# Routing by struck-out scores, one bank at a time, and row statistics for the layer norms

### What does this kernel compute?

```python
def topk_sparsify(weights, k):                      # k = 4
    topk_vals, topk_idx = jax.lax.top_k(weights, k)
    one_hot_mask = jax.nn.one_hot(topk_idx, N, dtype=weights.dtype)
    sparse = (one_hot_mask * topk_vals[..., jnp.newaxis]).sum(axis=-2)
    return sparse / (sparse.sum(axis=-1, keepdims=True) + 1e-08), topk_idx

logits_fk = einsum('bsd,nd->bsn', x @ W_fk + b_fk, emb_fk_n)    # and the same for rk
w_fk, _ = topk_sparsify(softmax(logits_fk), 4)
w_rk, _ = topk_sparsify(softmax(logits_rk), 4)
h   = einsum('bsnr,bsn->bsr', einsum('bsd,ndr->bsnr', x, f_know), w_fk)
out = einsum('bsnd,bsn->bsd', einsum('bsr,nrd->bsnd', h, r_know), w_rk)
```

### What does the change do?

Route's VectorE work is rewritten: for each bank the top eight values are taken from the raw scores, and the four best are replaced in a copy by a mark (`match_replace`), which is compared to give the chosen ones (`hot`). The place of every neuron, plus 65536 where it was chosen, goes through another top eight (`won`), whose first four values are the places. The softmax sum, the indices and the weights come last. Bank 0 goes first; its striking runs by chunks of 3 tiles as scores arrive. Seven tiles instead of three are scattered inside route.

The layer norms use `bn_stats` and `bn_aggr` per row. The attention's projection weights and bias are loaded in prepare, and the bias is added there. In attend, constants and mixing matrices are loaded on two queues. In slots, TensorE gets 10, 28 and 11 matmuls whose result nobody reads.

```diff
-FIRST_TILES = 3
+FIRST_TILES = 7
...
-def centred(nc, ch, ln_sq, ln_std, h, xc, sq, stats, n=1):
+def row_statistics(nc, ch, ln_var, ln_std, h, bn, stats, n=1):
     v = nc.vector
...
+    rows = h.shape[1]
+    for r in range(rows):
+        ch.mark(v.bn_stats(bn[:, r, :], h[:, r, :]))
+    ch.wait()
+    for r in range(rows):
+        ch.mark(v.bn_aggr(stats[:, 0:2, r], bn[:, r, :]))
+    ch.wait()
+    v.memset(bn[:, 0, 0:1], 0.0).then_inc(ln_var, 1)
     ch.eng.wait_ge(ln_std, n)
     ch.then(v.reciprocal(stats[:, 3], stats[:, 2]))
+
+def scaled_rows(nc, h, out, stats, by):
+    for r in range(h.shape[1]):
+        last = nc.vector.tensor_scalar(out[:, r, :], h[:, r, :], stats[:, 0, r:r + 1], by[:, r:r + 1], ALU.subtract, ALU.mult)
+    return last
...
# prepare, VectorE, ahead of the wait for the gram matrices
+            v.wait_ge(proj_in, 2 * 16)
+            ch.then(op.tensor_tensor(h[:], h[:], projb[:].unsqueeze(1).to_broadcast([HALF, PAIRS, D]), ALU.add))
...
# route, TensorE
+            pe.wait_ge(h_sb, 4)
+            rows_turned(0)
+            pe.wait_ge(w_in, 2 * 16)
+            pe.wait_ge(h_sb, 8)
+            features(0)
+            features(1)
...
+            scores(0, 0)
+            scores(0, 1)
+            rows_turned(1)
+            features(2)
+            features(3)
+            scores(0, 2)
+            scores(0, 3)
...
+            for c in range(CHUNKS):
+                scores(1, c)
+            counts(0)
+            overflow_owners(0)
+            counts(1)
+            overflow_owners(1)
...
# route, VectorE
+            def struck(f, c):
...
+                for i in tiles:
+                    ch.mark(op.max(vals[f][:, i, :], L[f][:, i, :]))
+                ch.wait()
...
+                for i in tiles:
+                    ch.mark(op.match_replace(out=hot[f][:, i, :], in_to_replace=vals[f][:, i, :], in_values=L[f][:, i, :],
+                                             imm_value=STRUCK))
+                ch.wait()
+                three = hot[f][:, TPC * c:TPC * c + TPC, :]
+                ch.then(op.tensor_scalar(three, three, STRUCK, None, ALU.is_equal))
+                for i in tiles:
+                    ch.then(op.tensor_tensor(cum[f][:, i + 1], cum[f][:, i], hot[f][:, i], ALU.add))
...
+            def placed(f):
...
+                for c in range(CHUNKS):
+                    v.wait_ge(r_ps[f], c + 1)
...
+                    ch.then(op.tensor_tensor(three, three, more, ALU.add))
+                    for i in range(TPC * c, TPC * c + TPC):
+                        ch.mark(op.max(won[f][:, i, :], place[f][:, i, :]))
...
+                op.tensor_copy(by_bank(pos, f), at).then_inc(pos_set[f], 1)
...
+            for c in range(CHUNKS):
+                struck(0, c)
+            v.wait_ge(c_in, 4 * 16)
+            placed(0)
+            owners(0)
+            for c in range(CHUNKS):
+                struck(1, c)
+            owners_out(0)
+            placed(1)
+            owners(1)
+            numbered(0)
+            numbered(1)
+            owners_out(1)
+            weighted(0)
+            weighted(1)
...
# slots, TensorE
+            def unread(n):
+                for _ in range(n):
+                    nc.tensor.matmul(bank(4, 128, 128), ident[:], ident[:], start=True, stop=True)
+
+            unread(10)
             pe.wait_ge(q["p_sq"], 1)
...
+            unread(28)
             pe.wait_ge(q["d_nrm"], 1)
...
+            unread(11)
             pe.wait_ge(q["d_sb"], 1)
```

More of the change, by code:

```diff
@@ L832, in pair, with mixing_in @@
             return a[:, :, PAIR * p:PAIR * p + PAIR]
+        def mixing_in(eng, half):
+            for h in range(HEADS_2):
+                g, m = divmod(HEADS_2 * half + h, GH)
+                eng.dma_start(Mbd[HD * h:HD * h + HD, half, :, HD * h:HD * h + HD],
+                              m_dram[B * g:B * g + B, m].rearrange("b a c -> a b c")).then_inc(q["m_in"], 16)
         @block.sync
         def _(sp):
[L836 to L840, removed]
+            mixing_in(sp, 0)
+            for dst, src in ((bncol, "bncol"), (mix, "mix"), (bv, "bv"), (parity, "parity")):
+                sp.dma_start(dst[:], t[src]).then_inc(q["c_in4"], 16)
             sp.wait_ge(q["zeros"], 1)
@@ L1134, in route @@
[L1134 to L1137, removed]
+        beyond, first = sb("beyond", [128, 2 * NEUR]), sb("first", [128, NEUR])
+        banks = range(2)
+        L, hot, mark, place = ([sb(f"{n}{f}", [128, FT, NEUR]) for f in banks] for n in ("L", "hot", "mark", "place"))
@@ new lines, in route @@
+        cum = [sb(f"cum{f}", [128, FT + 1, NEUR]) for f in banks]
+        junk = sb("junk", [128, NEUR])
+        vals, won = ([sb(f"{n}{f}", [128, FT, 8]) for f in banks] for n in ("vals", "won"))
+        idx, widx = ([sb(f"{n}{f}", [128, FT, 8], U32) for f in banks] for n in ("idx", "widx"))
+        idf, widf, posf, tile_f, wv = ([sb(f"{n}{f}", [128, FT, TOPK]) for f in banks]
+                                       for n in ("idf", "widf", "posf", "tile_f", "wv"))
+        same = [sb(f"same{f}", [128, FT, TOPK, TOPK]) for f in banks]
@@ new lines, in route @@
+        top, sums, norm = ([sb(f"{n}{f}", [128, FT]) for f in banks] for n in ("top", "sums", "norm"))
+        cnt, cnti, nbf = ([sb(f"{n}{f}", [128, k], dt) for f in banks] for n, k, dt in
+                          (("cnt", 1, F32), ("cnti", 2, I32), ("nbf", 1, F32)))
+        nbw, start = ([sb(f"{n}{f}", [128, NEUR]) for f in banks] for n in ("nbw", "start"))
+        endc, gt, ef = ([sb(f"{n}{f}", s) for f in banks] for n, s in (("endc", [128, 1]), ("gt", [128, OVERFLOW]), ("ef", [1, OVERFLOW])))
@@ L1162, in _, with rows_turned @@
+            sp.wait_ge(xr_in, 16)
+            sp.wait_ge(h_out, 16)
         @block.tensor
         def _(pe):
-            pe.wait_ge(q["c_in"], 8 * 16)
-            pe.wait_ge(q["set_up"], 1)
+            def rows_turned(part):
+                pe.wait_ge(xn_set, part + 1)
+                for g in range(4 * part, 4 * part + 4):
+                    half, r = g % 2, g // 2
+                    if part:
+                        pe.wait_ge(x_sb, g - 3)
+                    for j in range(4):
+                        last = nc.tensor.transpose(ps[g % 4][0:HALF, HALF * j:HALF * j + HALF],
+                                                   xn[:, 4 * r + j, HALF * half:HALF * half + HALF], ident[0:HALF, 0:HALF])
+                    last.then_inc(x_ps, 1)
@@ new lines, in features, with scores @@
+            def features(c):
+                pe.wait_ge(x_sb, 2 * c + 2)
+                if c >= 2:
+                    pe.wait_ge(f_sb, c - 1)
+                for half in range(2):
+                    last = nc.tensor.matmul(ps[4 + c % 2][:, 0:CHUNK], Wf[:, half, :], xT[:, half, CHUNK * c:CHUNK * c + CHUNK],
+                                            start=(half == 0), stop=(half == 1))
+                last.then_inc(f_ps, 1)
+            def scores(f, c):
+                n = CHUNKS * f + c
+                if f == 0:
+                    pe.wait_ge(f_sb, c + 1)
+                if n >= 2:
+                    pe.wait_ge(l_sb[(n - 2) // CHUNKS], (n - 2) % CHUNKS + 1)
+                for j in range(TPC):
+                    last = nc.tensor.matmul(ps[6 + n % 2][:, NEUR * j:NEUR * j + NEUR],
+                                            fT[64 * f:64 * f + 64, 128 * (TPC * c + j):128 * (TPC * c + j + 1)],
+                                            embT[64 * f:64 * f + 64, :], start=True, stop=True)
+                last.then_inc(l_ps[f], 1)
@@ L1188, in _ @@
[L1188 to L1199, removed]
-                                            fT[64 * f:64 * f + 64, 128 * (4 * n + j):128 * (4 * n + j + 1)],
-                                            embT[64 * f:64 * f + 64, :], start=True, stop=True)
-                last.then_inc(q["l_ps"], 1)
@@ new lines, in deviations, with turned_out, features_out @@
+                nc.scalar.activation(stats[:, 2, rows], stats[:, 1, rows], ACT.Sqrt, bias=eps[0:HALF]).then_inc(ln_std, 1)
+            def turned_out(part):
+                for g in range(4 * part, 4 * part + 4):
+                    half, r = g % 2, g // 2
+                    act.wait_ge(x_ps, g + 1)
+                    nc.scalar.activation(xT[:, half, CHUNK * r:CHUNK * r + CHUNK], ps[g % 4][0:HALF, 0:CHUNK],
+                                         ACT.Copy).then_inc(x_sb, 1)
+            def features_out(c):
+                act.wait_ge(f_ps, c + 1)
+                nc.scalar.activation(fT[:, CHUNK * c:CHUNK * c + CHUNK], ps[4 + c % 2][:, 0:CHUNK], ACT.Identity,
+                                     bias=bf[:]).then_inc(f_sb, 1)
@@ new lines, in _ @@
+            scores_out(0, 0)
+            scores_out(0, 1)
+            turned_out(1)
+            features_out(2)
+            features_out(3)
+            for f in banks:
+                for c in range(CHUNKS):
+                    if (f, c) not in ((0, 0), (0, 1)):
+                        scores_out(f, c)
```

(117 more changed lines are left out.)

312 lines of the change are left out of this document (128 added, 184 removed).

### What does the profiler show before the change?

How to read it: one execution, slowest core, us unless ns; L and a number is a source line. 1 busy time by engine, 2 the same in 40 slices (tenths; PEclk the granted TensorE clock), 3 DMA queues, 4 the chain that set the end, 5 groups by cost and what they waited for, 6 DMA issues and landing times. The chain is left out here.

```text
span 1368.5 us, 17828 instructions
## 1 busy us (share of the span) xinstructions
PE 734.0 (54%) x6919; PEld 463.5 (34%) x6919; DVE 620.3 (45%) x1210; ACT 281.3 (21%) x466; POOL 257.5 (19%) x240
## 2 busy tenths in 40 slices
PE   6954984508999754040049970002781006976663
PEld 2432741306777542030026640001451004632222
DVE  6635449976878654978002211200332535122222
ACT  1211332204766503000013320000220102200000
POOL 4010000001111000205630007774005720000000
PEclk9985996857999966565569995555996556799986
DMA  8031030029200003001869991243992239799993
GB/s 289 1 70 34 1 48 0 0 48 422 101 2 2 2 20 104 0 0 35 313 227 337 297 335 56 81 155 105 385 357 93 72 93 346 287 427 424 429 414 86
DMA packets 111042, 222.36 MB, mean 162 GB/s; under 512 B 32048, under 2 KB 78160, under 8 KB 106352
## 3 DMA queue, kind: packets, MB, share of 16 engines
q1 hardware_dynamic: 75312, 176.80, 35.9%
q10 hardware_dynamic: 27712, 28.45, 6.2%
q0 software_dynamic: 7936, 16.00, 4.1%
HBM read 166.81 MB, written 54.39 MB: 162 GB/s over the span
## 5 line engine op out<-in xcount | busy, mean ns | idle before, releaser
L1549 PE MATMUL psT<-keep_ident,rd_xb 128*128 128x128 f32 (+1 forms) x336 | 62.6, 298 | 234.4 <-DMA rd_xb<-g_slots 141.6
L1675 DVE COPY rd_yb<-psO 128x256 f32<-128x256 f32 (+1 forms) x112 | 55.0, 491 | 250.1 <-PE psO L1587 150.3
L1617 ACT ACTIVATE rd_xT<-psT 128x256 f32<-128x256 f32 (+1 forms) x104 | 48.5, 480 | 423.5 <-PE psT L1549 408.4
L1549 PEld LDWEIGHTS psT<-keep_ident,rd_xb 128*128 128x128 f32 (+1 forms) x336 | 35.2, 140 | 261.0 <-DMA rd_xb<-g_slots 144.4
L1492 POOL DMA_INDIRECT rd_got<-f_slots,keep_pos x48 | 47.0, 979 | 132.7 <-DMA f_slots<-rd_yb 118.4
L1492 POOL DMA_INDIRECT rd_got<-r_slots,keep_pos x48 | 50.6, 1054 | 108.1 <-DMA r_slots<-rd_yb 93.7
L900 PE MATMUL psY<-S,mix 128*96 128x288 f32 x192 | 59.9, 470 | 1.6 <-DVE GX L1021 1.6
L1999 DVE COPY hrow_s<-pss 128x384 f32<-128x384 f32 x32 | 16.4, 552 | 89.9 <-PE pss L1866 89.9
L1104 POOL DMA_INDIRECT x_slots<-keep_rows_in,keep_pos x48 | 50.3, 1049 | 30.4 <-issue 14.0
L1104 POOL DMA_INDIRECT g_slots<-hf,keep_pos x48 | 49.4, 1030 | 14.6 <-issue 14.6
L1886 PE MATMUL pss<-w_s,hT_s 128*32 128x192 f32 x768 | 39.3, 359 | 21.1 <-DMA w_s<-in_slot_w 21.1
(11 more groups left out here) (352 smaller groups left out, 1650.6 us busy)
## 6 DMA issues: line engine op xcount, KB each, us to landing
w_s<-in_slot_w SPq DMA_DIRECT2D x32, 2304.0 KB, 29.0
x_slots<-zeros SPq DMA_DIRECT2D x12, 896.0 KB, 12.1
rd_xb<-x_slots SPq DMA_DIRECT2D x28, 384.0 KB, 6.5
r_slots<-rd_yb ACTq DMA_DIRECT2D x28, 384.0 KB, 5.1
g_slots<-zeros SPq DMA_DIRECT2D x8, 896.0 KB, 20.6
f_slots<-rd_yb ACTq DMA_DIRECT2D x28, 256.0 KB, 5.8
rd_xb<-g_slots SPq DMA_DIRECT2D x28, 256.0 KB, 4.9
rd_ws<-in_f_static SPq DMA_DIRECT2D x8, 576.0 KB, 11.3
```

What stands on the lines that cost most here:

```text
L1549: last = nc.tensor.transpose(psT[n % 4][0:rows, at:at + 128], xb[G % ROWBUFS][:, lo:lo + rows], ident[:])
L1617: last = nc.scalar.activation(xT[n % 4][0:rows[0], 0:2 * each], psT[n % 4][0:rows[0], 0:2 * each], ACT.Copy)
L1675: op.tensor_copy(yb[G % ROWBUFS][:, cols * h:cols * h + cols], psO[n % 4][:, 0:cols]).then_inc(y_sb, 1)
```

### How fast was the old version?

| what | before |
|---|---|
| median of 3 runs | 1373.61 us |
| profiled execution: its own time, its span | 1370.19 us, 1368.5 us |
| mean granted TensorE clock | 0.756 |
| busy: PE, DVE, ACT, POOL | 734.0, 620.3, 281.3, 257.5 us |
| first VectorE instruction of route | 486.33 us |
| second half of route's normalised rows written | 521.95 us |
| first VectorE pass over the complete scores | 539.07 us |
| places of bank 0 written | 629.47 us |
| last VectorE instruction of route | 645.86 us |
| routed: first instruction, first load of slots | 653.58, 701.16 us |
| slots: first instruction | 1125.99 us |

### What happened to the run time?

The kernel now needs 6.4% less time.

The changed kernel took 1290.28 us, the median of 4 runs (1280.31 to 1303.9), against 1373.09 us before (median of 4 runs): the ratio is 0.9364, 95% interval [0.9314, 0.9413]. The ratio leaves out the run of 1303.9 us, since a program now and then runs some per cent longer at a lower granted clock, whatever the kernel (0.770 in that run, 0.778 to 0.785 in the others). The profiled execution took 1290.77 us, its span is 1289.0 us, 79.5 us less than before.

What follows compares the result with a forecast made beforehand. One chain was taken to set the end: VectorE's places, GpSimd's scatters of bank 0, then the first slot load. 1373.6 less 61, 8, 2 and 5 gave 1297, predicted as 1296 us, range 1274 to 1317.

Steps and rivals of the forecast that it cites:

- 61 us for route and the start of routed: Slot loads of routed start near 641 us instead of 701.2, as places come earlier and 20 scatters remain: 61 us won.
- norms after the embedding: The two layer norms after the embedding, made shorter, were to save 8 us.
- the last norm: The last layer norm before the slots, made shorter, was to save 2 us.
- 5 for the slots: A warmer TensorE at the start of slots was to save 5 us, weight loads then bounding the end.
- The path: VectorE works out places, GpSimd scatters bank 0 in 48 indirect transfers, only then the first slot load starts.
- Places of bank 0 near 545 us instead of 629: In route, 12 us of striking, about 18 of counts and places, and shorter work before bring bank 0's places near 545.
- Not all of it arrives: Bank 1 and weights follow on VectorE, some 55 us, so route ends near 601 and routed starts near 605, not 653.6.
- The slot loads queue behind the static weights: In routed, scatters end near 631, but twenty 576 KB weight loads need over 30 us, holding slot loads until about 641.
- the layer norm saves "roughly 5 each": In route, the norm drops from five passes of 1.75 us per half to about 5 us, saving roughly 5 each.
- The other side, 1380 us,: Strikes, statistics and short steps cost three times their price, VectorE slows GpSimd's scatters: 1380 us; chance of slower 0.02.

### Why was the prediction right?

The forecast was 1296 us, from 1274 to 1317, by a sum of 61 us for route and the start of routed, 8 for the norms after the embedding, 2 for the last norm and 5 for the slots. (The terms leave 1297.6, which the working writes as 1297 and the last line as 1296.) Measured were 1290.28 us, and 64.8, 9.1, 1.4 and 3.1 us in the profiled executions. The path was right; the worth of the layer norm in route and the bytes of the weight loads were not.

**The main cause.** Route ends when VectorE's list of work ends, and that time shrank from 159.5 to 112.2 us, 47.3 us. With the old route alone put back, everything else kept, the kernel took 1354.14 us instead of 1290.28, and its stretch from route's first VectorE instruction to routed's first result was 222.5 us, that of before within 0.1 us. So the stage carries the gain. Inside it, 24.6 of the 47.3 us lie behind VectorE's first pass over scores: four places per token are now read off by one top-eight over 128 numbers per tile and bank, 0.2 us each, where one-hot arrays of 3072 elements were built (3.35 us each, and 9.80 for one that ran beside a GpSimd product of 9.70 us), multiplied and reduced. The other 22.7 us lie ahead of that pass, where no one-hot array is involved: TensorE's first product starts 0.7 us into the stage instead of 6.1, because it no longer waits for loads; the bias pass of 3.3 us is gone; the layer norm is shorter; and scores are taken by chunks instead of all at once. Of these only the layer norm was put back alone, so how much each of the others gives, and how much the strikes give by themselves, is not shown.

The remaining 17.5 us of the 64.8 lie behind route. 3.9 us are handover: before, GpSimd's last scatter ended the stage at 649.1 us, 3.2 after VectorE. 13.6 us are there because 16 more scatters are done inside route; with 3 tiles scattered inside instead of 7 the stretch was 13.3 us longer. The whole time of that kernel, 1293.01 us, was only 2.7 longer, as other stages came out shorter, so these 13 us stand on the traces alone.

**Places of bank 0 near 545 us instead of 629, measured from a start at 486.** That is 58.7 us into the stage; it was 60.2. Striking a bank (the top eight of each row, then the four best replaced by a mark) was put at 12 us and took 12.9; counts and places at 18, and took 17.3. Bank 1 and the weights behind them were put at 55 us and took 52.0. Taking the price of a strike from an index search of the same shape was right: 276 against 284 ns.

**Not all of it arrives.** The forecast was that the early places only hide scatters, and that the stage ends with VectorE 114.7 us after its start (112.2 measured). Confirmed in the traces: with both banks struck before the places of bank 0, these came 12.7 us later and the first result of routed only 1.2 us later. The whole time of that kernel, 1304.73 us, does not settle it: its two shorter runs took 1287.62 and 1297.96 us, the two longer 1311.51 and 1315.41, and what lengthened those was not found.

**The slot loads queue behind the static weights.** Forecast: first slots usable near 641 us on the timeline of before, 155 us into route. Measured: first transpose at 629.55, 153.4 us into route. With 3 tiles scattered inside route instead of 7 the first result came 13.3 us later, not the 20.3 us of 16 scatters at 1.27 us; with 9 instead of 7 it came 0.3 us sooner, not 10, and the first slot load took 12.9 us from issue to use instead of 3.1. On each DMA engine descriptors are consumed in ring order, says the Trainium skill (DMA: Bandwidth & Descriptors, Queues, rings and completion order). The trace with 9 tiles agrees: the slot loads, issued on the same queue 12.5 us after the first of twelve 384 KB loads, are first used 12.9 us after their issue. So seven tiles are enough here: what bounds the first product is 20 weight loads that start only with the stage.

The bytes of this step were wrong, and the time came out partly by luck. The forecast had twenty loads of 576 KB, over 30 us at 350 GB/s. The trace has eight of 576 KB and twelve of 384 KB, by which the same estimate gives 27 us. But 16 loads of 96 KB for the chosen blocks and 20 scatters, 3.5 MB together, move in the same time, and the forecast left them out. From the first weight load's issue to the first transpose it was 37.4 us (592.14 to 629.55), against 36 forecast. The 61 us themselves are taken between unlike points, an issue at 701.2 and a use near 641, and even these are 60.2 apart; from use to use (704.26 to 641) the forecast was 63.3 us.

**The step that was mis-sized: the layer norm saves "roughly 5 each" in route.** The forecast's own prices, five passes of 1.75 us against 5 us, give 3.75, and VectorE's part measured 3.7 us per half. The whole worth is 13.4 us, though: with the five-pass norm back in all stages the kernel took 1316.01 us, and route's stretch was longer by that much. What was missed is TensorE's clock. The five passes leave TensorE idle for 5.2 and 8.1 us; its transposes then take 2.77 us instead of 1.60 and its 36 score products 7.77 instead of 4.70, and VectorE waits 4.4 us for scores. From those transposes to the last score the granted clock was 0.50 with five passes, 35.7 us, and 0.78 in the changed kernel, 23.2 us. The kernel before shows it too: after idles of 5.6 and 8.2 us its transposes took 2.77 and 2.79 us at 0.50. The Trainium skill (TensorE: Matmul & The Clock Gate, Loop structure matters more than you think) says that a long DMA wait between matmuls lets TensorE go cold; here the waits are for VectorE and not for a DMA, and the trace agrees, by the same instructions at either speed. The sum hid the miss, since the front of the stage came out right as a whole: up to the first pass over scores it lost 22.7 us, against 23.3 by the forecast's terms (10 for the norms, 3.3 for the bias, 4 for the loads and 6 for striking beside the scores).

**Norms after the embedding, 8 us.** Prepare's stretch fell by 9.1 us, and rose by 10.7 with the five-pass norm back.

**The last norm, 2 us.** Bank 1's part of routed fell by 1.4 us and rose by 2.1 with the five passes back, but it lies between 163.4 and 169.3 us in the six kernels that are alike there, so a term of this size is not settled by single traces.

**Slots, 5 us for a warmer TensorE.** Filler matmuls bring the first weight product forward by 6.9 us (52.5 to 45.6 us into the stage), and in the profiled execution 3.1 us arrive at the end; without them the stage is back at 242.7 us. In the mean of six kernels with filler the product comes 7.0 us sooner and the stage is 5.8 us shorter than in the two without, close to the term. That the stream of weights takes back part of such a gain was foreseen; how much varies, from 3.6 us in the changed kernel's trace to nothing in one other.

**The other side, 1380 us,** needed strikes, statistics and short steps at three times their price, and scatters slowed by VectorE. A row of statistics took 0.27 us (2.17 us for eight), and the 28 scatters beside VectorE's work came 1.31 us apart in the mean. The fear for the scatters had ground in the kernel before: four of the 12 in route took 1.75 to 2.01 us instead of 0.97, each beside a VectorE product of two arrays over 1536 elements, and they came 1.62 us apart. Those products are gone, and the longest scatter in the changed kernel's route took 1.38 us.

### What carries over to other kernels?

Where one engine's list of work closes a stage, price the list, not the first result that another engine waits for: an early result buys only what can be hidden behind it. Moving a producer forward stops paying when the next load in the same queue has not landed, and that can be read ahead from the bytes in front of it. A shorter pass on VectorE can be worth nearly twice its own time (13.4 us for 7.4 here) where TensorE waits for it and its granted clock falls in the wait. And a mean over a group of instructions can hide one that ran beside another engine's work: look at the shortest and the longest before pricing it.

### What did the runs show of the hardware?

On 128 partitions, top-eight instructions over 128 numbers came 0.20 us apart, and replacements with their load of values 0.26 us apart. The same 128 products of 64 columns took 20.8 us at a granted clock of 0.50 and 14.4 at 0.74.

Scattering rows by indirect DMA held 1.27 us per transfer of 128 rows while 353 GB/s moved in all. The last one was seen complete 4.5 us after its issue ended (617.98 to 622.48), with 413 GB/s moving meanwhile; in the kernel before, with the weights landed and 69 GB/s, it was 1.4 us (699.78 to 701.16).

VectorE and GpSimd slowed each other in the kernel before. A VectorE pass over 3072 elements took 9.80 us instead of 3.35 while GpSimd worked on a product of the same size, another over 1536 took 3.07 instead of 1.75 beside the end of a GpSimd product. Both ended about a pass's length after GpSimd did (584.3 against 581.1 us, 620.7 against 619.1), while two passes that had begun just before GpSimd kept their 3.35 and 1.76 us. Scatters took up to 2.01 us instead of 0.97 beside VectorE products of two arrays. That they ran at the same time is in the timeline; what they contend for no run here shows.
